# Moving one group's query products into the FFN steps, and one weight turn into a wait

## The diff under test

The two query jobs of group 3 go from the end of step 9 to position "a" of step 11; the four value-output jobs (`wvo`, products of the value and output weights) go from steps 11, 13, 15, 17 to 13, 15, 17, 19. The first half of the w2 integers is turned in step 26 instead of step 27, and the unused products of step 26 go from 8 to 3.

```diff
-WARM_TURNS = {3: 8, 10 + 16: 8}
+WARM_TURNS = {3: 8, 10 + 16: 3}
...
-    9: [("b", "query", (3, 0)), ("b", "query", (3, 1))],
-    11: [("a", "wvo", 0)],
-    13: [("a", "wvo", 1)],
-    15: [("a", "wvo", 2)],
-    17: [("a", "wvo", 3)],
+    11: [("a", "query", (3, 0)), ("a", "query", (3, 1))],
+    13: [("a", "wvo", 0)],
+    15: [("a", "wvo", 1)],
+    17: [("a", "wvo", 2)],
+    19: [("a", "wvo", 3)],
     20: [("a", "out", (0, 0))],
     22: [("a", "out", (0, 1))],
-    27: [("a", "w", 2), ("b", "dg", 0)],
+    26: [("a", "w", 2)],
+    27: [("b", "dg", 0)],
```

## The program it belongs to

```python
xn = layernorm(x)
# attention: 16 heads, 4 groups of keys; q, k = (128 plain, 64 rotated), causal
kv_c = xn @ W_kv_down;  q_c = xn @ W_q_down
attn = softmax(mask(q @ k.T * scale)) @ v
# FFN on integers: one scale for all of x, one per row of a weight
h = gelu((qx @ qw1.T) * (sx * sw1) + b1)
f = (qh @ qw2.T) * (sh * sw2) + b2          # sh = max|h| / 127
out = x + attn @ W_o + f
```

## Where the time went without the edit

| what | value |
|---|---|
| time, median of 3 runs | 166.81 us (166.17 to 167.0) |
| the profiled execution's time | 167.1 us |
| its span on core 4, the slowest | 164.9 us, mean granted TensorE clock 0.990 |
| span of the other seven cores | 162.7 to 163.5 us, clock 0.999 to 1.000 |
| median span of die 0 | 162.9 us, clock 1.000 |
| busy on core 4: PE, DVE, ACT, POOL | 149.6, 100.1, 87.0, 62.1 us |

### One profiled run, no edit

One profiled execution on the slowest core, in us unless ns is written; L12 is line 12 of the kernel. 1 busy time (PEld: TensorE's weight loads), 2 busy tenths in 40 slices (PEclk: granted clock), 3 DMA queues, 4 the chain that ended last, 5 costly groups with the idle time before them and its releaser, 6 DMA issues.

```text
span 164.9 us, 2857 instructions; the slowest of 8 cores (162.7 to 164.9 us)
## 1 busy us (share of the span) xinstructions
PE 149.6 (91%) x1054; PEld 98.3 (60%) x1058; DVE 100.1 (61%) x195; ACT 87.0 (53%) x158; POOL 62.1 (38%) x70
## 2 busy tenths in 40 slices
PE   4979999988999999599949999898998998999983
PEld 3756466457657575295825734374575767766762
DVE  0477469998479178817626277878865565374311
ACT  3024231428596563665764599967666743275410
POOL 3210040299959904999000899960000400000000
PEclk9999999999999999969999999999999999999999
DMA  4689949993597070000000000000000000000000
GB/s 123 202 171 186 313 123 238 236 342 94 184 294 99 16 246 0 0 0 4 0 0 0 4 0 0 0 0 0 4 0 2 0 4 0 0 4 2 0 32 32
DMA packets 7181, 12.17 MB, mean 74 GB/s; under 512 B 3712, under 2 KB 4736, under 8 KB 6912
## 3 DMA queue, kind: packets, MB, share of 16 engines
q1 hardware_dynamic: 7168, 12.00, 27.1%
HBM read 11.21 MB, written 0.26 MB: 70 GB/s over the span
## 4 chain that ended last, share of the span: by engine, by line
PE 69%; DVE 13%; ACT 7%; issue 6%; DMA 3%; POOL 1%; SPq 0%; DVEq 0%; POOLq 0%
PE psum L922 56%; PE psum L1125 8%; DMA x_sb<-in_x 3%; DVE small L791 3%; PE psum L1006 2%; PE psum L933 2%; ACT gelu_win L629 1%; DVE bnst L678 1%; DVE q L856 1%; DVE q_swap L854 1%; ACT x_sb L552 1%; DVE q_swap L855 1%; ACT p_sb L617 1%; ACT scale_rows L597 1%; DVE small L705 1%
## 5 line engine op out<-in xcount | busy, mean ns | idle before, releaser
L922 PE MATMUL psum<-keys,q 128*128 128x512 f32 (+3 forms) x96 | 37.8, 508 | 1.4 <-DVE q L865 0.9
L791 DVE TENSOR_REDUCE small<-psum 128x1 f32<-128x512 f32 (+7 forms) x32 | 22.9, 749 | 14.8 <-PE psum L922 14.8
L617 ACT ACTIVATE p_sb<-psum,small 128x512 f32<-128x512 f32 (+7 forms) x32 | 23.5, 740 | 8.4 <-DVE small L791 8.4
L354 ACT ACTIVATE pt<-psum 128x512 f32<-128x512 f32 x24 | 13.9, 596 | 19.9 <-PE psum L1125 19.9
L800 DVE TENSOR_REDUCE small<-gelu_win 128x1 f32<-128x1024 f32 x16 | 18.9, 1216 | 8.9 <-ACT gelu_win L629 8.9
L922 PEld LDWEIGHTS psum<-keys,q 128*128 128x128 f32 x96 | 14.9, 191 | 11.8 <-issue 9.3
L629 ACT ACTIVATE gelu_win<-psum,small 128x1024 f32<-128x1024 f32 x16 | 18.6, 1201 | 4.9 <-PE psum L922 4.4
L1125 PE MATMUL psum<-identf,p_sb 128*128 128x128 f32 x144 | 20.3, 284 | 0.7 <-ACT p_sb L617 0.7
L1125 PEld LDWEIGHTS psum<-identf,p_sb 128*128 128x128 f32 x144 | 16.7, 145 | 3.8 <-issue 2.4
L922 PE MATMUL psum<-pt,kv_tok 128*64 128x128 f32 x288 | 18.1, 278 | 0.0
L922 PEld LDWEIGHTS psum<-pt,kv_tok 128*64 128x64 f32 x288 | 15.9, 139 | 1.7 <-issue 1.3
(11 more groups left out here) (111 smaller groups left out, 225.7 us busy)
## 6 DMA issues: line engine op xcount, KB each, us to landing
w_raw<-in_w SPq DMA_DIRECT2D x2, 1024.0 KB, 10.2
wo_sb<-in_w_o SPq DMA_DIRECT2D x1, 2048.0 KB, 10.3
x_sb<-in_x SPq DMA_DIRECT2D x3, 512.0 KB, 5.8
wqn<-in_wqn_t SPq DMA_DIRECT2D x4, 384.0 KB, 7.3
tab<-in_tab_k SPq DMA_DIRECT2D x2, 512.0 KB, 8.6
wq<-in_wqr SPq DMA_DIRECT2D x4, 192.0 KB, 7.0
x_sb<-in_x SPq DMA_DIRECT2D x2, 256.0 KB, 3.8
keys<-keys SPq DMA_DIRECT2D x2, 256.0 KB, 12.5
```

The source lines that it names most:

```text
L354: eng.activation(dst, src, ACT.Copy).then_inc(S[f"pt_in{k}"], 1)
L617: ins = act.activation(p_sb[m % 2][:, c0:c0 + w], s[:, c0:c0 + w], ACT.Exp, bias=sm["mcol"][:, nb:nb + 1], accum_out=sums_of(n)[:, at:at + 1])
L791: ins = dve.tensor_reduce(sm["mcol"][:, nb:nb + 1], slot[n % 2][:, c0:c0 + w], AX.X, ALU.max, negate=True)
L922: return pe.matmul(dst, lhs, rhs, start=start, stop=stop, skip_group_check=True)
```

## On the chip

New time over old: 1.0127, so slower.

The changed kernel takes 169.24 us (169.0 to 169.63, 4 runs) against 166.91 us of the kernel before in the same comparison; the ratio is 1.0127, with a 95% interval of 1.0098 to 1.0156. It is 1.3% slower, more than the spread of the runs explains.

The account below looks back on a forecast made before the run. The prediction took TensorE to set the pace, held at step 18 by GpSimd's late integers. It summed 166.81 + 2.0 (FFN) - 0.5 (w2 turn) = 168.3, plus 0.9 for clock: likeliest 169.2 us, range 167.4 to 171.0.

Parts of the forecast that it names:

- The chain of waits: Before step 18: later query products delay ScalarE's copies, GpSimd's rotation and integers, so TensorE stands for 3.3 us.
- The idle 1.35 us ahead of the query products goes away: Before group 3's query products: TensorE's 1.35 us wait, put down to VectorE's copy of probabilities, vanishes.
- The copies of the queries end near 94.4 us and the integers are ready near 103.3: ScalarE's group 3 query copies end near 94.4 instead of 91.07; GpSimd's integers near 103.3 instead of 99.96.
- TensorE arrives at step 18 at about 100 and stands for 3.3 us: Five fills and two value-output jobs lie between query products and step 18, so TensorE waits 3.3 us for integers.
- The FFN ends 2.0 us later: Step 18 starts 1.5 us later, one more 0.95 us value-output job follows, 0.4 us of waiting vanishes: about 2.0 us.
- The w2 turn at step 26 gives 0.5 us: At step 27, turned w2 integers and their copy leave the path; step 26 pays a little: 0.5 us gained.
- The clock may fall, at even odds for 0.9 us: The stall before step 18 may lower TensorE's clock; about even odds of one loss add 0.9 us.
- the price of one loss: Estimate of one clock loss: 2.0 us, by which profiled core 4, at 0.990, ran longer than die 0's median.
- a way to the other side: Step 18 not held by integers: lost 1.35 us idle and 0.5 us give 165.0 us; faster overall had chance 0.08.

## Review

### Why the prediction was right on the time, and which terms were off

The main cause of the slower kernel: GpSimd works through its list in order, and there the integers of the core's own batch stand behind the rotation of group 3's queries. Step 18, the first FFN step on the own batch, needs these integers. Moving the query products to step 11 made that rotation start 2.84 us later, so TensorE stood idle for 3.50 us before step 18, and in the profiled run its clock fell after that on five of eight cores. With the integers written ahead of the rotation the same kernel took 162.93 us instead of 169.24; with unused products run during the wait it took 166.65 us (the kernel before took 167.22 us beside both).

The prediction was 169.2 us in the range 167.4 to 171.0; measured were 169.24 us. The chain of waits was right; that the two times agree so closely is luck, as the last terms below show. Point by point:

- *The idle 1.35 us ahead of the query products goes away.* It did: TensorE starts the next fill straight after the turned probabilities.
- *The copies of the queries end near 94.4 us and the integers are ready near 103.3.* They ended at 93.91 and 102.81 on the same core. The chain was right, both forecast times were 0.5 us too late. The prediction had added up whole durations, and neighbouring rows overlap: from the turned probabilities of step 9 (84.17 us) to the query products (89.43 us) TensorE needed 5.26 us, while the durations of the rows between them add up to 5.72 us.
- *TensorE arrives at step 18 at about 100 and stands for 3.3 us.* It arrived at 99.47 and stood for 3.50 us.
- *The FFN ends 2.0 us later.* On cores at full clock the stretch from the turned probabilities of step 9 to the first scores of step 26 grew from 30.29 to 31.98 us, 1.69 us. This term was mis-sized by 0.3 us: with the integers earlier than forecast, step 18 started about 1.1 us later than before (102.96 us against about 101.8), not 1.5 us.
- *The w2 turn at step 26 gives 0.5 us.* It gave 0.9 us: from the first scores of step 26 to the end core 3 needed 50.6 us before and 49.7 us after, and with this move alone it needed 49.7 us too. Its 0.5 us is what the products ahead of the probabilities are worth: the turned probabilities of step 27 start 7.52 us after the first scores of step 26, not 8.02 us. ScalarE's 1.02 us copy, which it also saw in the path, adds to that: ScalarE's work on these probabilities starts 8.15 us after the same scores, not 9.14 us. This term was mis-sized by 0.4 us.
- *The clock may fall, at even odds for 0.9 us.* This term was too small. The clock fell on five of eight cores in the profiled run and cost about 1.6 us on four of them (33.6 against 31.98 us) and 2.6 us on the fifth. The metric takes the slowest core, and here some core paid every time: in each of the four runs of the changed kernel at least two cores had a mean clock of 0.98 or less, while in 13 runs of the kernel before no core was below 0.99. An average of paying and not paying was the wrong term. The 2.0 us that the prediction took as the price of one loss came from a loss in another place, between 60 and 82 us, which core 4 has before and after.

The longer FFN stretch and the w2 turn together are 1.69 - 0.9 = 0.8 us, and the clock adds 1.6: 2.4 us, against 2.33 us measured (169.24 - 166.91). The predicted sum met the time by luck: its FFN term less its gain (1.5 us) was 0.7 us too large and its clock term (0.9 us) 0.7 us too small. The clock's price is not sharper than 1.6 to 2.6 us: with the unused products in the wait, which took the loss of clock away, the time fell by about 2.5 us.

The prediction named a way to the other side, that step 18 is not held by the integers, at 165.0 us. The kernel with the integers written first is that case: it took 162.93 us, 2.1 us less, so the gain was priced too small. The FFN stretch then fell to 28.3 us, 2.0 us under before, where the prediction had counted the lost 1.35 us alone; a wait of 0.43 us for ScalarE's GELU, ahead of the fill of step 21, is gone too. The rest of the miss is the turn of w2 (0.9 us, not 0.5) and the clock loss between 60 and 82 us, which that kernel's profile does not have.

The order on GpSimd fits the Trainium skill, PSUM — Partial Sum Buffer, section "Engine vs sequencer instructions": GpSimd's queue is strictly first in, first out. The trace agrees: in the run with the integers first GpSimd began them at 78.99 us, so their inputs were there; behind the rotation it stood idle for 15.50 us up to 94.14 us, waiting for the queries, and began them only at 100.64 us.

### What to carry to other kernels

Before moving a job to a later step, follow its output to the engine that waits for it, and read what stands behind that wait in the engine's own list: here the delayed output was not needed soon, but the next item in GpSimd's list was. Long idle time on an engine is no sign of slack if its list is in order; GpSimd was 37% busy and held TensorE up for 3.50 us. When a wait is unavoidable on TensorE, count the lowered clock after it too, at the full price if the metric is the slowest of many cores.

### What the runs showed of the hardware

The same wait, 3.48 to 3.50 us on all cores, lowered the clock on five cores and left three alone, and among the five the point differs: core 0 already ran step 18's four products in 1.86 us, while core 4 ran them in 1.02 us and slowed only in the next job (1.79 us for the value-output job, 1.08 at full clock). Breaking the idle time up with unused products, so that 0.79 us of it remained, kept the clock at 1.00 on all eight cores from 98 to 112 us. A shorter wait was no safeguard: in the kernel before, TensorE idled 0.71 us up to 68.19 us and 1.27 us up to 70.11 us on core 4, and its granted clock reads 0.50 from 70 to 73 us. Core 3 had the same two waits and kept 1.00.

The durations fit two levels: 1.86 against 1.02 us is close to the factor of two between 1.2 and 2.4 GHz. The Trainium skill, TensorE: Matmul & The Clock Gate, section "The HAM clock gate (the "warmup" mystery)", names these two levels. The trace agrees by the 1.86 and 1.02 us and by the granted clock of 0.50. The same section of the Trainium skill also says that the point at which the clock rises differs between runs of one kernel; here the point at which it falls differs between the cores of one run.
